# Output product behind the aggregation, and a node phase with four row buffers and shared rows, in a two-layer graph kernel

**Profile.** How to read it: one execution, slowest core, us unless ns; L and a number is a source line. 1 busy time by engine, 2 the same in 40 slices (tenths; PEclk the granted TensorE clock), 3 DMA queues, 4 the chain that set the end, 5 groups by cost and what they waited for, 6 DMA issues and landing times.

```text
span 2199.1 us, 77090 instructions
## 1 busy us (share of the span) xinstructions
PE 2063.9 (94%) x20542; PEld 1504.6 (68%) x20542; DVE 1556.8 (71%) x5123; ACT 1264.9 (58%) x6604; POOL 1597.1 (73%) x1703
## 2 busy tenths in 40 slices
PE   7889999999999999999989999999999999999998
PEld 7667677777767677777756666666666666666665
DVE  4658777776868767777756676776776777776775
ACT  7546565565656556565535565565565565565565
POOL 3667777777777777777747777777777777777775
PEclk9889899998989989898979999999999999999999
DMA  7565454454545445454523444444444444444443
GB/s 220 163 184 135 123 135 124 128 134 118 135 123 138 124 128 133 124 132 121 133 75 101 107 112 107 108 112 108 107 112 108 107 112 108 107 112 107 108 112 85
DMA packets 255406, 267.67 MB, mean 122 GB/s; under 512 B 73376, under 2 KB 219129, under 8 KB 255231
## 3 DMA queue, kind: packets, MB, share of 16 engines
q0 software_dynamic: 81088, 141.05, 25.8%
q1 hardware_dynamic: 142872, 107.26, 17.6%
q10 hardware_dynamic: 31399, 18.79, 3.1%
HBM read 219.44 MB, written 47.43 MB: 121 GB/s over the span
## 4 chain that ended last, share of the span: by engine, by line
PE 65%; issue 8%; ACT 7%; POOL 6%; DMA 6%; DVE 3%; SPq 2%; DVEq 0%; ACTq 0%; POOLq 0%
PE aps L918 25%; PE wps L898 12%; PE wps L896 7%; PE tps L945 7%; POOL G L1157 6%; PE tps L1237 4%; DMA G<-table,idx 3%; PE hps L891 2%; ACT T L1419 2%; PE tps L946 2%; ACT agg_sb L923 1%; DVE Pr L905 1%; ACT agg_sb L928 1%; PE tps L1239 1%; PE tps L1241 1%
## 5 line engine op out<-in xcount | busy, mean ns | idle before, releaser
L1157 POOL DMA_INDIRECT G<-table,idx x1662 | 1574.8, 948 | 546.0 <-issue 445.8
L918 PE MATMUL aps<-Pr,S 128*32 128x160 f32 (+1 forms) x13296 | 721.2, 340 | 50.4 <-DVE Pr L905 38.8
L918 PEld LDWEIGHTS aps<-Pr,S 128*32 128x32 f32 x13296 | 451.2, 111 | 232.5 <-issue 166.1
L905 DVE TENSOR_TENSOR Pr<-wps,G 128x288 f32<-128x288 f32 x1385 | 550.1, 447 | 0.0
L1588 DVE TENSOR_TENSOR wps<-wps,meta_sb 128x96 f32<-128x96 f32 x552 | 145.4, 263 | 380.2 <-PE wps L898 206.4
L898 PE MATMUL wps<-tp_sb,query 64*128 64x224 f32 x1662 | 390.1, 368 | 0.0
L907 DVE TENSOR_TENSOR Pr<-wps,G 128x384 f32<-128x384 f32 x554 | 304.3, 549 | 89.8 <-DMA G<-table,idx 71.3
L1594 DVE TENSOR_TENSOR S<-wps,meta_sb 128x384 f32<-128x384 f32 x552 | 307.0, 556 | 62.5 <-DVE wps L1588 49.4
L896 PE MATMUL wps<-fc_sb,hid 100*128 100x192 f32 x1662 | 341.2, 344 | 0.0
L1403 ACT ACTIVATE agg_sb<-aps 128x64 f32<-128x64 f32 x554 | 122.3, 221 | 375.7 <-PE aps L918 357.9
L898 PEld LDWEIGHTS wps<-tp_sb,query 64*128 64x128 f32 x1662 | 291.0, 187 | 62.2 <-issue 59.3
(11 more groups left out here) (172 smaller groups left out, 1798.2 us busy)
## 6 DMA issues: line engine op xcount, KB each, us to landing
query<-query_t SPq DMA_DIRECT2D x139, 192.0 KB
G<-table,idx POOLq DMA_INDIRECT x1662
rad<-split_d SPq DMA_DIRECT2D x417, 54.0 KB
accin<-acc SPq DMA_DIRECT2D x138, 113.8 KB
acc<-sums SPq DMA_DIRECT2D x544, 20.0 KB
acc<-zero ACTq DMA_DIRECT2D x69, 113.8 KB
split_d<-rad_p SPq DMA_DIRECT2D x70, 108.0 KB
rad_f<-rad_q SPq DMA_DIRECT2D x70, 72.0 KB
```

What stands on the lines that cost most here:

```text
L905: return dve.tensor_tensor(out_p[:, :, col:col + 3 * V1].rearrange("p c (d v) -> p c d v", d=3), w[:, :, w_col:w_col + V1].unsqueeze(2).br ...
L918: return nc.tensor.matmul(out_ap, s_ap, p_ap[:, cols], start=start, stop=stop, tile_position=tile)
L1157: pool.indirect_dma_start(out=G[:, j, c, :], out_offset=None, in_=table[n][:, :], in_offset=bass.IndirectOffsetOnAxis(ap=idx[:, j, c:c + 1 ...
```

**Old kernel.**

| what | before |
|---|---|
| median of 3 runs | 2204.62 us (2203.72 to 2209.38) |
| the profiled execution: time, span | 2200.91 us, 2199.1 us |
| PE busy | 2063.9 us (94%) |
| DVE, ACT busy | 1556.8 us, 1264.9 us |
| POOL busy | 1597.1 us (73%) |
| gathers (L1157), 1662 of them | 1574.8 us busy, 948 ns each, 546.0 us idle before them, 445.8 of it "issue" |
| granted TensorE clock, mean | 0.956 |

**Computes.**

```python
h  = relu(layernorm(x))
h0, h1 = h_s @ W_l1_0 * z, h_v @ W_l1_1 * z            # node table
w  = silu(edge_features @ W_fc1) @ W_fc2                # 192 weights per edge (layer 1: edge_query @ tp_weight, 224)
e0, e1 = h0[src], h1[src]                               # gather of table rows
mid_s = [w0*e0*y0, w3*sum(e1*y1)]; mid_v = [(w1*e0) x y1, w2*e1*y0]
ns, nv = segment_sum(mid_s, dst), segment_sum(mid_v, dst)
x  = x + skip(h) + [ns @ W_l2_0, nv @ W_l2_1] * z       # output product
```

**Patch.** In the edge passes `output` moves behind `aggregate` in step j = 1, and ScalarE's `window_sums` behind `pack`. In the node phase rows get four buffers (two in G, which is not yet used), VectorE writes the rows 1 and 3 of every five, the loads of x no longer stand behind row stores, and the variance chain of VectorE runs earlier. The small pieces (`vector_late`, the transpose of z69, the first indices) are spread over the tiles in place of the end, and GpSimd's conversions are cut in four pieces. ScalarE's loop over batches is unrolled.

```diff
@@ edge passes, TensorE
                                     radial_weights(i + (j + 1) // QUAD, (j + 1) % QUAD)
                                     if n == 0 and j in (1, 2) and within(i - LAG - 1, 0, NTILE):
                                         (node_transposes, node_project)[j - 1](i - LAG - 1, g - 1)
+                                    aggregate(i, j)
                                     if j == 1 and within(i - 1, 0, NQUAD):
                                         output(i - 1)
-                                    aggregate(i, j)
                                     if within(g - 1, 0, NSUP):
                                         transposes(g - 1, (j - 1) % 2, i if j == 1 else None)
@@ edge passes, ScalarE
-                                    if j == 1 and within(i - 1, 0, NQUAD):
-                                        window_sums(i - 1)
                                     if n == 0 and j in (1, 2) and within(i - LAG - 1, 0, NTILE):
                                         pack(g, j % 2, lambda: (node_transposed_out, node_row)[j - 1](i - LAG - 1))
                                     else:
                                         pack(g, j % 2)
+                                    if j == 1 and within(i - 1, 0, NQUAD):
+                                        window_sums(i - 1)
@@ node phase, buffers
-            rows_out = [sem(f"rows_out{n}{b}") for b in range(2)]
+            ROW_BUFS = 4
+            rows_out = [sem(f"rows_out{n}{b}") for b in range(ROW_BUFS)]
+            rows_g = G[:, :, :, :].rearrange("p j c f -> p (j c) f")
+            def rows_of(q, first, last):
+                b = q % ROW_BUFS
+                if b < 2:
+                    return rows2[:, b, first:last, :]
+                return rows_g[:, (b - 2) * BATCH + first:(b - 2) * BATCH + last, :]
+            ROWS_DVE = (1, 3)
@@ node phase, SyncE
                     load_x(4, 6, loaded[0])
+                    sp.wait_ge(loaded[1], 16)
+                    load_x(6, 8, loaded[1])
                     for q in range(NBATCH):
...
                         if q == 0:
-                            sp.wait_ge(loaded[1], 16)
-                            load_x(6, 8, loaded[1])
-                        if q == 1:
                             sp.wait_ge(x_more, 16)
                             load_x(8, NBATCH, x_more)
@@ node phase, VectorE
+                    moments_sums(1)
+                    moments_scaled(1)
+                    variance(1)
+                    dve.wait_ge(z_in, 16)
+                    def table_row(t):
+                        q, r = t // BATCH, t % BATCH
+                        waits_alone(dve, o_ps, t + 1, 1)
+                        if r == ROWS_DVE[0] and q >= ROW_BUFS:
+                            dve.wait_ge(rows_out[q % ROW_BUFS], 16 * (q // ROW_BUFS))
+                        dve.tensor_scalar(rows_of(q, r, r + 1)[:, 0, :], projected(r), z_sb[:, t:t + 1], None, ALU.mult).then_inc(row_dve, 1)
...
-                            if within(q + 1, 0, NBATCH) and r < 3:
-                                (moments_sums, variance, scale_shift)[r](q + 1)
-                            if within(q + 1, 0, NBATCH) and r == 0:
-                                moments_scaled(q + 1)
+                            if r == 1 and within(q + 1, 0, NBATCH):
+                                scale_shift(q + 1)
                             if within(q + 2, 0, NBATCH):
-                                if r >= 1:
-                                    statistics(i + 1, b, range(r - 1, r) if r < BATCH - 1 else range(r - 1, BATCH))
+                                if r < BATCH - 1:
+                                    statistics(i + 1, b, range(r, r + 1) if r < BATCH - 2 else range(r, BATCH))
+                                else:
+                                    moments_sums(q + 2)
+                                    moments_scaled(q + 2)
+                                    variance(q + 2)
+                            if within(t - 2, 0, NT) and (t - 2) % BATCH in ROWS_DVE:
+                                table_row(t - 2)
@@ setup
-                vector_late = [radial_weight_parts, output_weights_0, output_weights_1, smallest_dst, largest_dst, window_check, rows_of_last_sums, select_last_sums]
+                vector_late = {24: radial_weight_parts, 29: output_weights_0, 37: output_weights_1, 39: z_of_tiles, 42: smallest_dst, 43: largest_dst,
+                               44: window_check, 45: rows_of_last_sums, 46: select_last_sums, 47: first_indices}
```

More of the change, by code:

```diff
@@ L353, in first_phase @@
                 u_in = [sem("u_in0"), sem("u_in1")]
+                loaded_0, loaded_1 = sem("loaded00"), sem("loaded01")
                 zt_ps, zt_done, z69_in, z1_ps = sem("zt_ps"), sem("zt_done"), sem("z69_in"), sem("z1_ps")
@@ L429, in gpsimd_setup @@
                     pool.wait_ge(big_in, 80)
-                    pool.tensor_copy(dst_f[:, :], dst_i[:, 0:NCH])
-                    pool.tensor_copy(base_f[:, :], base_bc[:, :]).then_inc(p_chain, 1)
-                    pool.tensor_copy(meta_sb[:, :, 1:5], y_sb[:, :].rearrange("p (c k) -> p c k", k=4))
-                    pool.wait_ge(p_chain, 2)
-                    pool.tensor_tensor(meta_sb[:, :, 0].rearrange("p (g c) -> p g c", c=CHUNKS),
-                                       dst_f[:, :].rearrange("p (g c) -> p g c", c=CHUNKS),
-                                       base_f[:, :].unsqueeze(2).broadcast_to([P, NSUP, CHUNKS]), ALU.subtract).then_inc(chk_in, 1)
+                    PIECES = 4
+                    parts = [slice(k * NSUP // PIECES, (k + 1) * NSUP // PIECES) for k in range(PIECES)]
+                    pool.tensor_copy(base_f[:, :], base_bc[:, :])
+                    for s in parts:
+                        cs = slice(s.start * CHUNKS, s.stop * CHUNKS)
+                        last = pool.tensor_copy(dst_f[:, cs], dst_i[:, cs])
+                    last.then_inc(p_chain, 1)
+                    for s in parts:
+                        cs = slice(s.start * CHUNKS, s.stop * CHUNKS)
+                        pool.tensor_copy(meta_sb[:, cs, 1:5], y_sb[:, 4 * cs.start:4 * cs.stop].rearrange("p (c k) -> p c k", k=4))
+                    pool.wait_ge(p_chain, 2)
+                    for s in parts:
+                        cs = slice(s.start * CHUNKS, s.stop * CHUNKS)
+                        last = pool.tensor_tensor(meta_sb[:, cs, 0].rearrange("p (g c) -> p g c", c=CHUNKS),
+                                                  dst_f[:, cs].rearrange("p (g c) -> p g c", c=CHUNKS),
+                                                  base_f[:, s].unsqueeze(2).broadcast_to([P, s.stop - s.start, CHUNKS]), ALU.subtract)
+                    last.then_inc(chk_in, 1)
                     pool.wait_ge(zeroed, 10)
@@ L457, in tensor_z, with tensor_z69 @@
                     nc.tensor.transpose(tps[0:NT, 0:P], z_sb[:, :], ident[:, :]).then_inc(zt_ps, 1)
-                def tensor_end(pe):
+                def tensor_z69(pe):
                     pe.wait_ge(z69_in, 16)
@@ L462, in tensor_end @@
                     nc.tensor.transpose(tps[0:TR, 0:NTILE], z69[:, :], ident[0:NTILE, 0:NTILE]).then_inc(z1_ps, 1)
+                def tensor_end(pe):
                     pe.wait_ge(z1_done, 1)
@@ L552, in select_last_sums, with z_of_tiles, first_indices, vector_end @@
                     dve.tensor_scalar(sel_last[:, :], row_f[0:WIN, TR:2 * TR], sum_row[0:WIN, 1:2], None, ALU.is_equal)
-                vector_late = [radial_weight_parts, output_weights_0, output_weights_1, smallest_dst, largest_dst, window_check, rows_of_last_sums, select_last_sums]
-                def vector_end(dve):
+                def z_of_tiles(dve):
                     dve.wait_ge(z1_ps, 1)
                     dve.tensor_copy(z1[:, :], tps[0:TR, 0:NTILE]).then_inc(z1_done, 1)
+                def first_indices(dve):
+                    dve.wait_ge(big_in, 80)
+                    for j in range(QUAD):
+                        dve.tensor_copy(idx[:, j, :], src_sb[:, j * CHUNKS:(j + 1) * CHUNKS]).then_inc(first_idx, 1)
+                vector_late = {24: radial_weight_parts, 29: output_weights_0, 37: output_weights_1, 39: z_of_tiles, 42: smallest_dst, 43: largest_dst,
+                               44: window_check, 45: rows_of_last_sums, 46: select_last_sums, 47: first_indices}
+                def vector_end(dve):
                     dve.wait_ge(chk_t, 1)
@@ L561, in vector_end @@
                     dve.wait_ge(chk, 2)
-                    dve.wait_ge(big_in, 80)
-                    for j in range(QUAD):
-                        dve.tensor_copy(idx[:, j, :], src_sb[:, j * CHUNKS:(j + 1) * CHUNKS]).then_inc(first_idx, 1)
                     dve.tensor_scalar(flag[:, :], worst1[:, :], 0.0, None, ALU.is_le)
-                node_phase(X, {"gpsimd": gpsimd_setup, "tensor": tensor_setup, "tensor_first": tensor_first, "tensor_z": tensor_z, "tensor_end": tensor_end,
```

(65 more changed lines are left out.)

**Outcome.** The edit cost 0.54% of the run time.

The changed kernel takes 2217.14 us (median of 6 runs, 2213.43 to 2218.99) where the kernel before, timed beside it, takes 2208.46 us (2203.72 to 2211.41): a ratio of 1.0054, 95% interval 1.0036 to 1.0071. The change makes the kernel slower by half a per cent, 8.7 us between the medians. The profiled execution has a span of 2211.4 us, 12.3 us more than before, at a mean granted clock of 0.98 in place of 0.956. Single executions scatter (31 later ones of the unchanged kernel took 2196.07 to 2214.21 us), so a few us of difference between two traces mean little by themselves.

The account below looks back on a forecast made before the run. GpSimd's gathers were taken to bound the kernel, some 2,070 of 2,199 us; second pass 0 to -3 us, first pass nearly 0, node phase -6 to -8 us gave 2197 us, range 2183 to 2213.

Parts of the forecast that it names:

- The pace: Both edge passes: GpSimd's gathers set the time, 1.245 us each, 12 a quad, so at least about 14.95 us a quad.
- The new stall: Edge passes, between output product and transposes: TensorE waits 0.68 us for the copy of the sums.
- a quad of TensorE in the first pass: First edge pass: TensorE's time for a quad goes from 13.6 to about 14.8 us.
- the product would no longer cover the wait for Pr: First edge pass: the aggregation would now wait for VectorE's Pr, at most 1.5 us at the product read, perhaps 0.5 usually.
- still below the gathers: nearly 0: First edge pass: TensorE's longer quad stays under the gathers' time, so nearly no change, ends of the lag uncertain by 8 us.
- the aggregation's wait, priced at 0.5 us: First edge pass: TensorE's wait for Pr ahead of the aggregation, perhaps 0.5 us in a usual quad.
- the node phase: -6 to -8 us: Node phase, before the first gather: less ScalarE work, earlier loads and a shorter end move that gather by -6 to -8 us.
- 0.89 us a tile: Node phase: ScalarE's pace before the change, read as 27 instructions, 9 tiles, in 8 us.
- The sum: Node phase: 0.12 us off each of 30 unblocked tiles, 3.6 us, plus 2 to 4 us from earlier loads and shorter end.
- The rival named on the slow side: First edge pass: quads of 15.3 us or more half-clock stretches, 69 quads losing 0.3 us each, 2218 us; slower had chance 0.22.

**Why the prediction was wrong.**

It forecast 2197 us, 7.6 us below the 2204.62 us that the kernel before had shown; the time was 2217.14 us, 8.7 us above the 2208.46 us measured beside it.

**The pace was read rightly.** It held that GpSimd's gathers pace both passes, 12 a quad at about 1.25 us. After the change 272 of them stand in 340 us of the second pass, 1.25 us each, and that pass takes 1056.5 us from its first gather to the end, 1056.1 before. The Trainium skill (DMA: Bandwidth & Descriptors, section Latency and other measured facts) puts the first byte of a DMA from GpSimd at about 1 us and names GpSimd's own work on it as the cause; the trace's 0.95 us busy for each gather agrees, and has 0.30 us more between two.

**The new stall was sized rightly.** It expected 0.68 us between the output product and the transposes, which must wait for the copy of the sums. Measured: 0.65 us. It expected a quad of TensorE in the first pass to grow to about 14.8 us. Measured: 14.88 us, up from 13.57 and 0.1 us under the gathers' 15.0 us (12 at 1.25 us). It also saw that the product would no longer cover the wait for Pr.

**The step that failed: "still below the gathers: nearly 0".** It took one stretch at 882 us, where TensorE lagged at half clock without holding GpSimd, for the whole pass. The first five quads are different. There GpSimd was held already before the change: a gather needs indices that VectorE writes behind its products, at most four groups ahead, and VectorE came late. These are two rows of the kernel before:

```profile
149.85 0.35 DVE L1625 TENSOR_TENSOR rad_r<-rad_f,rad_p 96x192 f32<-96x192 f32 x1 [6.43 <-ACT rad_p L1391]
...
154.65 0.94 POOL L1157 DMA_INDIRECT G<-table,idx  x1 [3.63 <-DVE idx L1619]
```

With the slack used up, what delays TensorE there, and VectorE behind it, delays the gathers and so the kernel. And the aggregation's wait, priced at 0.5 us with the cover gone, is up to 4.57 us there; the product could have filled 1.7 us of it. This is the main cause of the outcome, shown by putting the new order into the first five quads and the last alone: 2214.35 us beside 2202.98 us, ratio 1.0059 (1.0039 to 1.0080). With those in the old order and all others of the first pass in the new one the time is that of the kernel before (0.9994, 0.9974 to 1.0014). TensorE's waits from 85 to 170 us rise from 9.7 to 18.0 us with only those quads changed. The clock doesn't explain it: 0.85 in that stretch lies among the 0.83 to 0.90 of the kernels with the old order there. In the changed kernel 69 gathers stand between 70 and 170 us in place of 75 (all three kernels with the new order in the first quads have 69, the five with the old order 73 to 76), and 6 gathers at 1.25 us are 7.5 us of the 12.3 us between the two traces. The rest falls just behind: GpSimd is held up to 232 us in the changed kernel, where it was free from 170 us on.

What makes those quads different is, as far as the traces show, the traffic. The accumulators are zeroed in them, and the DMA engines are 0.88 busy from 110 to 120 us in the changed kernel and 0.69 from 85 to 170 us in the kernel before, against 0.48 to 0.50 in the middle of the pass. The store of rad_p (three bf16 parts of the edge features; ScalarE may not write the next ones until it has landed) was issued at 113.11 us in the changed kernel and had landed when ScalarE went on at 118.48 us, some 5.4 us; in a quiet moment ahead of the first quad it took 1.96 us. The Trainium skill (DMA: Bandwidth & Descriptors, section Latency and other measured facts) has HBM's latency at 0.2 us on average and 2 us at high load, the larger part of a DMA's fixed cost; the trace has the same direction, and with 3.4 us a larger growth, whose parts no run here separates. That the zeroing itself is what delays this store was read from the traces and not tried apart. In the old order the product, 1.8 us and up to twice that at half clock, ran in the wait for Pr as soon as its T was there; in the new order it comes on top. The new stall at the transposes has the smaller part: in those quads it is 0.44 us four times, 1.8 us of the 8.3 us by which the waits grew. Each of the two was read from rows; no run has one without the other.

**The second step that failed, the node phase: -6 to -8 us forecast, none seen.** The first gather came at 70.92 us (70.98 before), and the new node phase alone gives 0.9997 (0.9977 to 1.0017, so a gain over some 5 us is excluded). Over all traces the first gather comes at 70.1 to 70.9 us with the new node phase and at 70.9 to 74.1 us with the old one. The gain was there for a while: ScalarE copies the transposed 30th tile at 38.01 us, at 44.08 us before. Most of this is a stall of the kernel before that is gone, in which ScalarE waited 2.35 us for a row store and TensorE fell to half clock; only a little is the pace, 0.93 us a tile from the 25th to the 30th in place of 1.02. (The forecast read 0.89 us a tile from a stretch of 8 us; that stretch holds 8 tiles, 1.00 us each.) The gain is then lost in one stop. The first two rows are one stretch before and after, the others the stop in the changed kernel:

```profile
24.00:32.00 8.00, 6.01 (x31) 6.01 (x31) 1.66 (x7) 5.07 (x15) 7.96 (x7) 0.57 0.94 293
...
24.00:32.00 8.00, 7.61 (x67) 7.30 (x66) 6.24 (x20) 7.22 (x23) 8.00 (x15) 1.00 0.69 214
...
44.96 0.19 DVE L286 TENSOR_SCALAR r<-u 64x64 f32<-64x64 f32 x1 [6.67 <-DMA v<-w_l]
...
47.68 0.66 PE L807 MATMUL wps<-ra,hT 96*128 96x64 f32 x2 [5.16 <-DVE rows L763]
```

The sum counted instructions that leave ScalarE and didn't ask what VectorE's order would now hold up. VectorE scales output weights at tile 29 and waits there 6.7 us for their loads; as its row copies stand behind that, TensorE stops for 5.2 us and then runs at half clock (0.57 from 48 to 56 us). Before, the same pieces stood in the last ten tiles, when the loads had long landed, and no row hung on VectorE. With the scaling five tiles later this wait was gone and the first gather still came at 70.11 us: TensorE then waited 5.3 us for another small load ahead of a transpose. What the node phase can win with all of these out of the way was not tried.

**The rival named on the slow side** was a quad over 15 us or more stretches at half clock, over 69 quads. Its direction came true and its mechanism did not: the quad stayed at 14.88 us, and the clock from 480 to 800 us rose from 0.92 to 1.00. That its 2218 us lies close to the 2217.14 us measured is chance.

**What to carry to other kernels.**

When an engine has slack over a pass as a whole, price a change to that engine where the slack is used up: list the first late issues of the pacing engine (here the gathers held by more than 0.30 us), and look at the same step there, not in a quiet stretch. An independent piece of work ahead of a wait is a cover, worth at most its own length and at most the wait behind it, and it belongs ahead of the wait at least in the quads where loads and stores are slow. An engine that takes over part of a chain brings along every wait that stands ahead in its own order, so its side work has to sit where its loads have long landed.

**What the runs showed of the hardware that wasn't expected.**

In this kernel TensorE's granted clock went with how its idle time was spread. Before, TensorE ran ahead until it waited for gathers, up to 2.4 us at a time, and then had stretches of some 14 us at the lower of its two levels (0.50, 1.2 GHz). The first row is such a wait, behind which the clock was 0.50 from 882 to 896 us; the second is the middle of the pass, 305.43 of 320 us busy at 0.92:

```profile
881.14 1.40 PE L918 MATMUL aps<-Pr,S 128*32 128x160 f32 x24 [2.23 <-DVE Pr L905]
...
480.00:800.00 320.00, 305.43 (x3187) 228.79 (x3187) 234.98 (x855) 180.57 (x840) 242.10 (x256) 0.92 0.49 127
```

After, the same work of some 256 gathers is done with about a microsecond of idle time in every quad, in pieces of 0.9 us at most from 300 to 1100 us, 293.30 of 320 us busy at 1.00:

```profile
480.00:800.00 320.00, 293.30 (x3238) 220.21 (x3237) 238.25 (x880) 184.12 (x856) 241.86 (x257) 1.00 0.48 129
800.00:1120.00 320.00, 292.78 (x3220) 219.18 (x3223) 235.68 (x871) 182.59 (x845) 242.16 (x256) 1.00 0.48 128
```

The clock follows the order in the loop of the first pass: 0.99 to 1.00 from 480 to 800 us in the three kernels that have the new order there, 0.90 to 0.93 in the five that have the old one. Whether the length of a single wait decides it or something else in the order was not tried apart. The higher clock is worth nothing in this kernel, as GpSimd paces that stretch: a better mean clock (0.98 against 0.956) stands beside a longer time.
